# Causal mask of the two-head score banks in VectorE's maximum, low parts on GpSimd, loads cut up and moved

## What was changed

The two-head banks get their causal mask from VectorE: one pass with add and maximum for each head, in place of a mask multiplication on TensorE and one reduction of the bank. The three score banks are used in turn over the whole run instead of starting anew with each group. The split of the maxima goes from ScalarE and VectorE to GpSimd, the low parts of the rotated queries and keys from VectorE to GpSimd (except the first ones), and the transposition of the maxima stands behind the dense pieces of its place and writes 128 rows, 96 of them from zeroed columns. Loads for the first output tiles go into the batch before the last, chunk by chunk, and those for phase 2 to other slots, in chunks. In the last batch the scaling of the attention's output goes to GpSimd, and the high parts of the last transposed x and the last copies of the attention's output go from ScalarE to VectorE.

```diff
-LO_SLOT = {7: 0, 13: 1, 15: 2, 22: 3, 25: 4}
+LO_SLOT = {7: 0, 14: 1, 15: 2, 22: 3, 25: 4}
+LAST_O = {26: 5, 30: 6}
-X_SLOT, STATS_SLOT, MEAN_SLOT, APPLY_SLOT = 26, 8, 12, 18
-SUMS_SLOT, INVERSE_SLOT = 7, 16
-WO_HI, WO_LO, O_LOAD, CTX_SCALE, CTX_HI, CTX_LO = 2, 4, 0, 5, 6, 7
+X_SLOT, MEAN_SLOT = 26, 14
+STATS_AT, APPLY_AT = {6: 0, 7: 1, 10: 2, 11: 3}, {18: 0, 19: 1, 22: 2, 23: 3}
+SUMS_SLOT, INVERSE_SLOT = 7, 18
+WO_HI, WO_LO, CTX_SCALE, CTX_HI, CTX_LO = 2, 4, 5, 6, 7
+WO_LOAD, RESIDUAL_LOAD = (14, 15, 22, 23), (27, 31)
+O_LOAD_AHEAD = {2: [(0, 0)], 3: [(0, 1)], 6: [(0, 2)], 7: [(0, 3)], 10: [(1, 0)], 11: [(1, 1)], 18: [(1, 2)],
+                19: [(1, 3)]}
+O_LOAD = {9: [(2, 0)], 10: [(2, 1)], 11: [(2, 2), (2, 3)], 13: [(3, 0)], 14: [(3, 1)], 15: [(3, 2), (3, 3)]}
-FFN_LOAD, FFN_HI, FFN_LO = 14, 19, 25
+FFN_LOAD, FFN_HI, FFN_LO = (2, 3, 6, 7), 19, 25
 def masked_by_max(n, heads):
-    return heads == 1 and n >= 2
+    return heads <= 2 and n >= 2
+def s_place(n, i, u):
+    return BANKS_OF * n + BANK_AT[i] + u
...
-        m_parts = sb("m_parts", [P, 2, 2, GROUP, TT], BF16)
+        m_parts = sb("m_parts", [P, 2, P // (GROUP * TT), GROUP, TT], BF16)
...
+            def prepare_first_tiles(slot):
+                if slot in WO_LOAD:
+                    c = WO_LOAD.index(slot)
+                    if c == 0:
+                        sp.wait_ge(raw_copied, 13 * DMA)
+                    sp.dma_start(to.wo[1][:, c].bitcast(F32), d["wo_raw"][P * c:P * (c + 1)]).then_inc(wo_loaded, DMA)
+                if slot in RESIDUAL_LOAD:
+                    load_residual(sp, d, to, 0, RESIDUAL_LOAD.index(slot))
+                for t, c in O_LOAD_AHEAD.get(slot, ()):
+                    if (t, c) == (0, 0):
+                        sp.wait_ge(inverse_stored, DMA)
+                    load_o_chunk(sp, d, to, 0, t, c)
+
             def prepare_batch_0(slot):
-                if slot == 0:
-                    sp.wait_ge(raw_copied, 13 * DMA)
-                    sp.dma_start(to.wo[1][:].bitcast(F32), d["wo_raw"].rearrange("(c p) n -> p c n", p=P)
-                                 ).then_inc(wo_loaded, DMA)
-                    load_residual(sp, d, to, 0, 0)
-                    load_residual(sp, d, to, 0, 1)
-                if slot == FFN_LOAD:
-                    sp.wait_ge(dense_ready, LAST_UNIT0)
+                if slot in FFN_LOAD:
+                    c = FFN_LOAD.index(slot)
+                    if c == 0:
+                        sp.wait_ge(dense_ready, LAST_UNIT0)
                     for at, name in ((0, "wg_raw"), (FIRST * P, "wu_raw")):
-                        sp.dma_start(w_lo[:, :, at:at + FIRST * P].bitcast(F32),
-                                     d[name].rearrange("(c p) n -> p c n", p=P)[:, :, 0:FIRST * P]
-                                     ).then_inc(ffn_loaded, DMA)
-                t = (slot - O_LOAD) // TT
-                if slot == O_LOAD + TT * t and t < TT:
-                    if t >= 2:
-                        sp.wait_ge(to.ctx_lo_ready, t - 1)
-                    load_o(sp, d, to, 0, t)
+                        sp.dma_start(w_lo[:, c, at:at + FIRST * P].bitcast(F32),
+                                     d[name][P * c:P * (c + 1), 0:FIRST * P]).then_inc(ffn_loaded, DMA)
+                for t, c in O_LOAD.get(slot, ()):
+                    sp.wait_ge(to.ctx_lo_ready, t - 1)
+                    load_o_chunk(sp, d, to, 0, t, c)
...
+                    if b == B - 2:
+                        prepare_first_tiles(slot)
...
+            def split_max(n):       # GpSimd; before: ScalarE copy, VectorE subtract
+                at = m_raw[:, n % 2, :].rearrange("p (q j) -> p j q", j=GROUP)
+                pool.wait_ge(max_done, BANKS_OF * (n + 1))
+                nc.gpsimd.tensor_copy(m_parts[:, n % 2, 0], at).then_inc(m_hi_ready, 1)
+                pool.wait_ge(m_hi_ready, n + 1)
+                nc.gpsimd.tensor_tensor(m_parts[:, n % 2, 1], at, m_parts[:, n % 2, 0], ALU.subtract).then_inc(m_split, 1)
             def iteration(b, has_next):     # GpSimd
                 for slot in range(TT * NKV):
+                    n = NKV * b + slot // TT + 1
+                    if slot % TT == 0 and n < GROUPS:
+                        split_max(n)
...
+                    if not has_next and (slot - CTX_SCALE) % TT == 0 and 0 <= slot - CTX_SCALE < TT * TT:
+                        scale_ctx(pool, to, 0, (slot - CTX_SCALE) // TT)
                     if has_next:
                         for s, at in enumerate(ROPE_SLOT):
                             if at == slot:
                                 rotate(b + 1, s)
+                                if s in REST_STEP:
+                                    rotated_low(b + 1, REST_STEP.index(s))
                     mask_probs(b, slot // TT, slot % TT)
...
             def row_max(n, g, i, between=()):     # VectorE
-                    dve.wait_ge(scores_ready, BANKS_OF * n + BANK_AT[i] + u + 1)
-                    bank = ps_s[:, (BANK_AT[i] + u) % S_BANKS, 0:heads * width]
+                    dve.wait_ge(scores_ready, s_place(n, i, u) + 1)
+                    bank = ps_s[:, s_place(n, i, u) % S_BANKS, 0:heads * width]
                     if masked_by_max(n, heads):
-                        nc.vector.tensor_tensor_reduce(out=bank, in0=bank, in1=mask_row[:, T - width:T], scale=1.0,
-                                                       scalar=LOWEST, op0=ALU.add, op1=ALU.max,
-                                                       accum_out=m_raw[:, g % 2, at:at + 1]).then_inc(max_done, 1)
+                        for j in range(heads):
+                            head = bank[:, width * j:width * (j + 1)]
+                            taken = nc.vector.tensor_tensor_reduce(
+                                out=head, in0=head, in1=mask_row[:, T - width:T], scale=1.0, scalar=LOWEST,
+                                op0=ALU.add, op1=ALU.max, accum_out=m_raw[:, g % 2, at + j:at + j + 1])
+                        taken.then_inc(max_done, 1)
...
+            def last_xt(kc):        # VectorE, the last batch; the high part was ScalarE's
+                unit = LAST_UNIT0 + TT + kc
+                dve.wait_ge(dense_ready, unit + 1)
+                nc.vector.tensor_copy(xt_hi[:, kc], dense_bank(unit)).then_inc(xt_hi_ready, 1)
+                xt_low(B, kc, unit)
+            def last_output(g):     # VectorE, the last three groups; was ScalarE's
+                dve.wait_ge(pv_done, NKV * (B - 1) + g + 1)
+                if g < NKV - 1:
+                    dve.wait_ge(o_stored[g % 2], DMA * (NKV // 2 * (B - 1) + g // 2))
+                nc.vector.tensor_copy(o_tile(B - 1, g), ps_o[:]).then_inc(o_evacuated, 1)
...
             def scores(b, g, i, j):     # TensorE
-                before = BANKS_OF * n + last_in_bank(BANK_AT[i] + u) + 1
+                before = s_place(n, i, u) - S_BANKS + 1
...
                         if (i, j) == (0, GROUP - 1) and n + 1 < GROUPS:
                             transposed_max(n + 1)
-                        for place, kind, k, piece in pieces.get((slot, j), ()):
-                            dense(b + 2 if has_next and kind == "T" else b + 1, kind, k, UNIT0[b] + place, piece)
```

More of the change, by code:

```diff
@@ L176, in load_o, with load_o_chunk, scale_ctx @@
 def load_o(sp, d, to, b, t):
+    for c in range(KC):
+        load_o_chunk(sp, d, to, b, t, c)
+def load_o_chunk(sp, d, to, b, t, c):
     o = d["o"][b].rearrange("g (j s w) t -> s (g j) w t", j=GROUP, s=2)[0]
[L179 to L183, removed]
+    heads, at = slice(P // DH * c, P // DH * (c + 1)), slice(P * t, P * (t + 1))
+    sp.dma_start(to.o_in[:, t % 2, c], o[heads, :, at]).then_inc(to.o_loaded[t % 2], DMA)
+    sp.dma_start(to.inverse[:, t % 2, c], d["inverse"][b, heads, at].unsqueeze(1).broadcast_to(
+        [P // DH, DH, P])).then_inc(to.o_loaded[t % 2], DMA)
 def load_residual(sp, d, to, b, t):
     sp.dma_start(to.x_res[:, t % 2], d["x"][b, P * t:P * (t + 1)]).then_inc(to.xres_loaded[t % 2], DMA)
-def scale_ctx(dve, to, b, t):
+def scale_ctx(engine, to, b, t):
     r = t % 2
-    dve.wait_ge(to.o_loaded[r], 2 * KC * DMA * (TT // 2 * b + t // 2 + 1))
-    dve.tensor_tensor(to.o_in[:, r], to.o_in[:, r], to.inverse[:, r], ALU.mult).then_inc(to.ctx_scaled, 1)
+    engine.wait_ge(to.o_loaded[r], 2 * KC * DMA * (TT // 2 * b + t // 2 + 1))
+    engine.tensor_tensor(to.o_in[:, r], to.o_in[:, r], to.inverse[:, r], ALU.mult).then_inc(to.ctx_scaled, 1)
 def ctx_high(act, to, b, t, parts):
@@ L573, in rest_op, with rotated_low @@
                                         ).then_inc(rope_stepped, 1)
+            def rotated_low(b, k):
+                r = k % 2
+                pool.wait_ge(rope_stepped, rope_step(b, REST_STEP[k]))
+                if k >= 2:
+                    pool.wait_ge(r_stored[k - 2], R_STORE[k - 2] * (b + 1))
+                else:
+                    pool.wait_ge(r_stored[N_ROPE - 1 - k], R_STORE[1] * b)
```

(59 more changed lines are left out.)

32 lines of the change are left out of this document (12 added, 20 removed).

## The computation

```python
B, T, _ = resid.shape
q = (resid @ Wq).reshape(B, T, 32, 16).transpose(0, 2, 1, 3)
k = (resid @ Wk).reshape(B, T, 8, 16).transpose(0, 2, 1, 3)
v = (resid @ Wv).reshape(B, T, 8, 16).transpose(0, 2, 1, 3)
q = q * cos + _rotate_half(q) * sin
k = k * cos + _rotate_half(k) * sin
qg = q.reshape(B, 8, 4, T, 16)
att = jnp.einsum('bhgqd,bhkd->bhgqk', qg, k) / math.sqrt(16)
att = jnp.where(jnp.tril(jnp.ones((T, T), dtype=bool)), att, -jnp.inf)
probs = jax.nn.softmax(att, axis=-1)
out = jnp.einsum('bhgqk,bhkd->bhgqd', probs, v)          # back to (B, T, 512), then @ Wo
# whole block
x = x + attention(_layernorm(x))
x = x + (silu(xt @ W_gate.T) * (xt @ W_up.T)) @ W_down.T  # xt = _layernorm(x)
```

## The kernel as it stood

| | before |
|---|---|
| median of 3 runs | 793.6 us (790.62 to 796.33) |
| profiled execution: its time, its span | 795.12 us, 793.4 us |
| mean granted TensorE clock | 0.978 |
| busy: PE, weight loads, VectorE, ScalarE, GpSimd | 756.0, 510.8, 440.7, 342.2, 211.5 us |
| attention | until about 390 us of the span |
| feed-forward layer | the rest |

### Its profile

The page is one execution under the profiler, slowest core; times in us unless marked ns, Lnnn a source line. Parts: engine busy times, 40 slices in busy tenths (PEclk is TensorE's granted clock), DMA queues, the critical chain, the costliest instruction groups (busy, mean ns, idle before and its releaser), DMA issues.

```text
span 793.4 us, 12117 instructions
## 1 busy us (share of the span) xinstructions
PE 756.0 (95%) x4209; PEld 510.8 (64%) x4240; DVE 440.7 (56%) x984; ACT 342.2 (43%) x684; POOL 211.5 (27%) x384
## 2 busy tenths in 40 slices
PE   5889999999999997999799999999999999999998
PEld 4634544544444543444488888888888888788886
DVE  6897888688877786898345553233323243241112
ACT  3427767766876776667643322111121111121111
POOL 4236764477446763244300000000000000000000
PEclk9859999999999999799999999999999999999999
DMA  7337676234323435361276200512004120020001
GB/s 264 107 93 241 212 247 209 75 88 121 117 78 100 118 90 189 113 210 42 83 221 205 74 27 4 170 40 80 27 1 162 50 79 26 0 107 0 1 1 53
DMA packets 74613, 81.84 MB, mean 103 GB/s; under 512 B 8720, under 2 KB 58384, under 8 KB 74352
## 3 DMA queue, kind: packets, MB, share of 16 engines
q1 hardware_dynamic: 73264, 79.98, 31.9%
q10 hardware_dynamic: 1296, 1.18, 0.5%
HBM read 57.02 MB, written 33.36 MB: 114 GB/s over the span
## 4 chain that ended last, share of the span: by engine, by line
PE 50%; DVE 0%; issue 0%; DVEq 0%
PE bank L1504 34%; PE ps_y L1556 15%; PE bank L1543 1%; DVE x_in L1486 0%; DVEq L1485 0%
## 5 line engine op out<-in xcount | busy, mean ns | idle before, releaser
L737 ACT ACTIVATE probs<-ps_t 128x512 f32<-128x512 f32 (+1 forms) x352 | 184.2, 562 | 88.5 <-PE ps_t L1148 88.1
L872 DVE CUSTOM_DVE_ANT_0 ps_s<-ps_s,mask_row 128x512 f32<-128x512 f32 (+1 forms) x240 | 145.4, 643 | 43.8 <-PE ps_s L1116 42.7
L1116 PE MATMUL ps_s<-k_rows,q_rows 96*128 96x256 bf16 (+3 forms) x512 | 146.9, 316 | 3.2 <-DVE m_raw L876 1.5
L1461 DVE TENSOR_TENSOR h<-h,bank 128x512 f32<-128x512 f32 (+1 forms) x44 | 30.3, 688 | 214.1 <-PE bank L1504 212.8
L1148 PE MATMUL ps_t<-q_rows,k_rows 98*128 98x512 bf16 (+1 forms) x352 | 129.1, 371 | 8.6 <-DMA q_rows<-m_t 5.8
L1399 ACT ACTIVATE h<-bank 128x512 f32<-128x512 f32 (+1 forms) x44 | 26.3, 597 | 146.3 <-PE bank L1504 146.3
L1161 PE MATMUL ps_o<-probs,v_ones 128*32 128x512 f32 (+3 forms) x1024 | 82.6, 441 | 4.6 <-ACT o_sb L747 0.2
L645 POOL TENSOR_SCALAR_AFFINE_SELECT probs<-probs 128x512 f32<-128x512 f32 x128 | 84.0, 657 | 0.0
L876 DVE TENSOR_REDUCE m_raw<-ps_s 128x2 f32<-128x512 f32 (+3 forms) x112 | 73.3, 678 | 17.4 <-PE ps_s L1121 15.2
L1405 ACT CAST h_hi<-h 128x512 fp32r<-128x512 f32 (+1 forms) x44 | 27.3, 620 | 126.6 <-DVE h L1461 126.6
L226 POOL TENSOR_TENSOR var_eps<-mean_var,eps 128x1 f32<-128x1 f32 x16 | 3.0, 189 | 285.6 <-DVE mean_var L221 285.6
(11 more groups left out here) (154 smaller groups left out, 1374.8 us busy)
## 6 DMA issues: line engine op xcount, KB each, us to landing
scratch_o<-o_sb SPq DMA_DIRECT2D x31, 256.0 KB, 2.2
q_rows<-scratch_q_parts SPq DMA_DIRECT2D x32, 192.0 KB
x_in<-in_x SPq DMA_DIRECT2D x16, 256.0 KB, 4.6
q_rows<-scratch_q_parts SPq DMA_DIRECT2D x32, 128.0 KB
x_res<-in_x SPq DMA_DIRECT2D x16, 256.0 KB, 2.7
o_in<-scratch_o SPq DMA_DIRECT2D x64, 64.0 KB
inverse<-scratch_inverse SPq DMA_DIRECT2D x64, 64.0 KB
out<-x_in SPq DMA_DIRECT2D x16, 256.0 KB, 2.0
```

The lines of the kernel that those rows point to most:

```text
L737: nc.scalar.activation(probs[:, g % 2, heads * u:heads * (u + 1), CHUNK_AT[c]:CHUNK_AT[c + 1]], ps_t[:, pos % S_BANKS, 0:heads * CHUNK_N[c ...
L872: nc.vector.tensor_tensor_reduce(out=bank, in0=bank, in1=mask_row[:, T - width:T], scale=1.0, scalar=LOWEST, op0=ALU.add, op1=ALU.max, acc ...
L1116: mm = nc.tensor.matmul(bank[:, place], q_rows[r][0:ROWS, j, P * q:P * (q + 1)], k_rows[r][0:ROWS, 0:width], start=(place == 0), stop=mask ...
L1461: nc.vector.tensor_tensor(h[0:m, r], h[0:m, r], bank[units["up", f] % BANKS][0:m, :], ALU.mult).then_inc(h_ready, 1)
```

## Timing with the edit

Faster: a run takes 2.3% less time than it did.

The changed kernel takes 773.75 us (median of 4 runs, 772.51 to 775.21) against 793.5 us (also 4 runs, 790.62 to 796.33); the ratio is 0.9769, with a 95% interval of 0.9745 to 0.9794. By this ratio, which the text goes by where it compares with the kernel before, that is 18.3 us less (the medians are 19.75 us apart), where 18.6 us were forecast. The profiled execution took 775.21 us, its span is 773.5 us, its mean granted clock 0.987.

What follows compares the result with a forecast made beforehand. It took TensorE to bound the attention stage. Masks 6.6 + banks 2 + loads 10 + end of attention 2 - GpSimd 2 = 18.6 us, so 793.6 to 775 us, range 766 to 786.

Steps and rivals of the forecast that it cites:

- TensorE bounds the stage: Attention stage, 60 to 300 us: TensorE is busy 233.13 of 240 us, more than VectorE, ScalarE or GpSimd.
- The term of 6.6 us: Attention groups: 60 mask multiplications leave TensorE, two in each of 30 groups, at 0.11 us each, 6.6 us less.
- VectorE's two passes in place of one reduction: Score banks in attention: about 0.1 us more a bank, 6 us in all, with VectorE staying behind TensorE.
- 10 of 10.9 us: Last batch: loads cut up and a batch earlier return about 10 us of 5.8 us wait and 5.1 us low clock.
- and its neighbours: Last batch: TensorE waits 5.8 us for the staged maxima, behind the 1 MB weight load and the loads beside it.
- score banks that turn evenly: Attention groups: banks turning three deep return 2 us of the 8.9 us that weight loads waited for row maxima.
- splits that come late: Attention groups: where rotations precede GpSimd's split of the maxima, TensorE may wait; 2 us allowed as a loss.
- The rival: GpSimd late at every group's split, 31 waits of 1 us more, near 806 us; slower by over 1% had 0.05.
- casts and copies moved to VectorE: End of attention, where TensorE waits for ScalarE's exponentials and casts: moving casts and copies returns 2 us.

## Review

### Why the total was right and its terms were not

**The main cause.** TensorE's order of issue bounds the attention stage, and the change takes work out of that order in every group: a full group fell from 10.69 to 10.15 us, and 24 groups from 248.19 to 238.62 us. Two things of like size make most of it. The masks of the two-head banks, two multiplications a group that went to VectorE: with them put back on TensorE the changed kernel took 777.8 instead of 773.75 us. The width of the small transposition of the maxima: padded with zero columns from 32 to 128 in the kernel before, and nothing else, it brought 792.1 to 786.9 us (ratio 0.9940, 0.9913 to 0.9966). The third cause is the loads, rearranged so that the small transfer of the maxima no longer waits behind them: alone in the kernel before they brought 791.15 to 788.8 us (ratio 0.9952, 0.9932 to 0.9973, so 3.8 us).

**The bound.** The forecast said that TensorE bounds the stage and that its work is to be priced by the distance of starts, 0.11 us for a mask multiplication, and not by its duration of 0.27 us. That held: two masks put back cost 0.23 us a full group. The term of 6.6 us (60 masks x 0.11 us) was too large in total, 4.0 us measured, because it counted every group; in groups that wait for something else, such as one of 10.54 us with the masks and 10.55 without, nothing was gained. That VectorE's two passes in place of one reduction stay hidden was right: they take 0.73 us a bank where it took 0.68 us, 0.05 us more against 0.1 estimated, and with the masks back on TensorE the kernel was slower and not faster.

**The term that was missing.** The forecast gave no price to the transposition of the maxima becoming 128 wide and going behind the dense pieces. Narrow again in the changed kernel, it made 777.5 us of 773.75. With 32 columns of weights between 128-wide multiplications it took 0.36 us of TensorE's order ahead of the dense pieces and 0.26 us behind them; with 128 columns 0.12 and 0.06 us. The multiplication itself lasts 0.23 us in every case: the loss is in the gaps on both sides. The narrow weight load starts 0.31 us after the scores multiplication ahead of it, the wide one together with it, and the next multiplication follows the narrow one after 0.16 us, the wide one after 0.02 us. The Trainium skill, in "TensorEngine Tiling (Array Packing)", section "Tiling Modes", says that changing the tiling mode drains TensorE; the gaps fit this, with 0.20 to 0.24 us more for the narrow one, though the profile shows no mode and so not that it is this drain. Padding with zero columns does more arithmetic and takes less time.

**The loads.** The forecast took 10 of 10.9 us: 5.8 us of TensorE's wait for the staged maxima and 5.1 us of low clock behind it, both read from one execution. The step that failed is the size: the loads alone brought 3.8 us. That the stall goes was right: the two groups of the stretch fell from 26.40 to 18.96 us with the loads alone. But that is 7.4 us and not 10.9 even against the trace that both figures were read from, so wait and low clock do not add up in full. With the loads alone TensorE was busy for 10.63 of the 12 us from 316 to 328 us, so it had slack there in which a lower clock costs nothing; that this is the reason is argued, not shown. The other part is the execution: it took 795.12 us at a clock of 0.978, the runs of before beside the loads 791.15 us at 0.983. The work lost to the low clock behind the wait was 5.1 us in that trace, and 3.4 and 1.7 us in the two other traces that had such a wait (of 2.9 and 3.7 us: with the transposition widened, and with the small loads put behind the transfer). So a cost that differs from trace to trace was booked as a fixed one. The cause was half right too. The forecast put the wait down to the 1 MB load "and its neighbours"; it was the neighbours. With the 1 MB load left ahead and only ten small loads put behind the transfer of the maxima, the transfer went out as soon as ScalarE had copied them, at 308.48 us, where it had gone out at 314.61 us. But the wait came back one group later, and the kernel took 792.0 against 792.1 us: SyncE issues one transfer after another, here at 0.78 us each in the mean, and what is put off one slot is still owed. The Trainium skill, in "DMA: Bandwidth & Descriptors", section "Rules for kernel authors", says that spreading transfers over issuing engines buys no bandwidth and "only saves sequencer issue time"; issue time is what was short here, and moving part of the loads a whole batch ahead spreads it in time instead. No run here issued them from another engine.

**The banks.** 2 us were given to score banks that turn evenly. With the old banks in the changed kernel it took 774.2 us, and a full group 10.15 us as with the new ones. The waits of weight loads for maxima that this term was read from, 8.9 us in all, even grew to 13.8 us, and were 13.8 us with the old banks too: the order of the banks does not bear on them.

**GpSimd.** 2 us were allowed for splits that come late. The rival, a late split in every group and 806 us, fell: in the changed kernel TensorE waits for GpSimd twice, 1.5 us in all, and the weight loads six times, 3.5 us. With the split on ScalarE and VectorE the late group fell from 11.40 to 10.14 us, the 24 groups by 1.3 us, and the median was the same, 773.74 us. These runs had a mean clock of 0.988 where the changed kernel's had 0.990, which is 1.5 us by an estimate like the one below, so whether the gain in the trace is real and hidden by the clock stays open. For the split the trace gives 1.3 us of the 2 allowed; the low parts on GpSimd were not run by themselves.

**The end of attention.** 2 us were expected of the casts and copies moved to VectorE. The stretch from the last transposition but one to the first feed-forward matmul fell by 2.0 us. Of this, 0.2 us are the masks and 0.1 us the width, by the traces with these undone. From the last transposition on it is 17.1 us in all four traces without the moved casts and 16.4 to 16.6 us in four with them. The fifth, with the split of the maxima moved back, had a low clock there. So the size fits, but no run isolates it.

**What stays open.** Masks (4.0 us), width (3.8 us when undone in the changed kernel, 4.8 us alone in the one before) and loads (3.8 us) are 11.6 to 12.6 of the 18.3 us. The traces put some 2 us at the end of attention, 1.4 us at the start, and up to 24 x 0.10 us on the place of the transposition, behind the dense pieces and not ahead of them; none of this was run by itself. Part of the rest is clock: the runs of the changed kernel had 0.990 in the mean, those of before 0.983. At half speed in the low stretches this is (0.017 x 792 - 0.010 x 774) = 5.7 us of lost work less, an estimate from those clocks, which contains what the cured stall gave back and what the clock of the start happened to be. So the total of 18.6 us was met in part by luck: the loads were taken too large by 6 us, the masks by 2.6 and the banks by 2, against which stand 4 to 5 us of the width that were missing, an allowance for GpSimd that was too large, and the start and the clock.

### What to carry to other kernels

On an engine that is bound by its order of issue, price an instruction by the distance of starts with and without it, neighbours included: a small multiplication of another weight width can cost more in its gaps than it lasts, and padding it to the width around it can be worth as much as taking work away. When a small, urgent transfer stands behind others, count the issues ahead of it on the same queue before blaming the bytes, and spread them over a long stretch, since putting them off by one step only moves the wait. Take the cost of a low clock from several runs, not from the one that was profiled, and do not add it in full to the wait ahead of it.

### What the runs showed of the hardware

- A 128x128 transposition with 32 columns of weights between 128-wide multiplications took 0.26 to 0.36 us of TensorE's order, with 128 columns 0.06 to 0.12 us; both last 0.22 to 0.23 us. The weight load itself takes 0.09 and 0.10 us.
- SyncE needed 8.55 us (306.06 to 314.61 us) for eleven issues of loads, and a transfer of 8 KB that had been ready since 307.6 us waited for it.
- Behind waits of TensorE of 5.8, 2.9 and 3.7 us the low clock cost 5.1, 3.4 and 1.7 us of work, so its cost did not follow the length of the wait.
- The granted clock of the start differs between runs of like kernels: of the span before the first groups the clock stood at 1.2 GHz for 23.9 us in the profiled execution of before, for 17.1 us in that of after and for 13.7 us with only the transposition widened. The mean of the span lay between 0.978 and 0.987 in the runs of the unchanged kernel.
